# Key rows of the third chunk of attention B: from a DRAM round trip to TensorE, and its scores eight slots earlier

## Chip, cores and metric

One Trainium2 chip, 8 NeuronCores, one launch. Each core runs the same program on its own inputs; nothing is exchanged between cores. The metric is the device time in microseconds (us) of the slowest core. The time of before is the median of three runs.

## What is computed

The input x is 2 batches of 1024 tokens with 128 features. Four residual layers follow each other: attention A, a routed block, attention B, the routed block again. In the reference's own words, shortened:

```python
x = x + attn_a(layernorm(x), Wq, bq, Wk, bk, Wv, bv, rel_emb)
x = x + ffn(layernorm(x), ...)
x = x + attn_b(layernorm(x), key, value, in_proj_weight, out_proj_weight)
x = x + ffn(layernorm(x), ...)
```

- Attention A has 16 heads of 8 features, a bias per head that depends on the distance of the two tokens (`rel_emb`), and no mask.
- Attention B has 16 heads of 8 features, is causal, and projects its result with `out_proj_weight`; its queries, keys and values all come from its own normalised input.
- In the routed block the kernel computes the layer norms with gain and shift that stand around it (`ln_g`, `ln_b`); it has no routed part.

## The kernel before

**Split.** Cores 0 to 3 take batch 0, cores 4 to 7 batch 1. Attention A is computed in full by every core of a batch; the queries of attention B are divided, 32 of each 128 tokens per core (`OWN`). Queries go in chunks of 256 tokens (`CH` = 4 chunks, c = 0 to 3; `W` = 256), heads in 4 groups of 4 (`GROUPS`).

**Attention A.** There are 16 stages n (4 chunks times 4 groups). A stage has 16 steps (`NS`): for each of 8 key blocks jb and each r of 2, one `("step", n, jb, r)`. A slot is the number of a step, 0 to 255; two slots are a block. A step is two matmuls on TensorE (PE, L730) into one of three ring banks of PSUM, and one exponential of 128x512 on ScalarE (ACT, L1028). `step` on PE waits for the exponential three slots back. After each block comes `weigh` (PE, L782, 8 matmuls) of the block before it. The row maxima that the exponentials need come from 16 `("score", ...)` units per stage, one matmul each on PE (L693), reduced on VectorE (DVE, L1220); they are made one to two stages ahead. The last ones, of stage 15, lie in slots 214 to 229. `combine` and `maxima` bring the maxima of a stage into the queries, for late stages through DRAM (L521, L526 on the queue of SP). `turn` and `empty` take a stage's result out.

**Attention B, chunk c.** It begins when attention A has finished chunk c. In this order: layer norms, `yT`, `kq` (keys and queries, L815 and L816), `split` (three bf16 parts of them, on GpSimd (POOL), L1497 to L1503), `qrows` (places the queries of all heads, PE L839, ACT L1076), key rows (below), and for each of 8 head pairs p: `bscore` (PE L857 and mask L858), its maximum (DVE L1330), its exponential (ACT L1091), `bT` (the transposes on PE, L867, and the copy out, L1099 on ACT or L1338 on DVE), for each group `bweigh` (PE L879, ACT L1107), then `bturn` (L888), `battT` (L894), `project` (L899), `ln_out`. Chunk c has 256 (c + 1) keys.

**Key rows.** `bscore` reads `k2b`, in which each head's keys stand in six slots of rows. For chunks 0 to 2, `store_kb` (item `kstore`, six DMAs, L533) writes the parts to DRAM and `load_kb` (item `kload`, two DMAs, L541) reads them back placed. For chunk 3 they are placed on the chip: `("krows", c, i)`, i = 0 to 3, is 6 matmuls of 256 columns on PE (L839, `make_rows`) for two head pairs, and one 128x512 evacuation, for odd i on ACT (L1065), for even i on DVE (L1321).

**Order.** `program()` lays all items out in one list, `PROGRAM`. Every engine goes through this list in order and does its own part of each item; nothing overtakes. `at(slot, item)` puts an item behind the step of that slot. For a chunk c of attention B the slots are counted from 16 `DONE[c]` (192 for c = 2): `AT_STEP` for the preparation, `B_FROM[c] + int(B_APART[c] * i)` for the i-th item of `attend_b(c)`, all rounded up to odd. For c = 2 this gave `qrows` in slot 219, `kload` in 221, the first `bscore` in 229.

**PSUM banks.** Four banks (`WORK`, 0 to 3) serve all units but steps and weighs. They are handed out in rotation when the list is made; `bscore` and `bT` with more than 512 keys (c = 2 and 3) take two neighbouring banks. `BEFORE[unit]` names the units that held these banks last, and PE waits in `begin` until they are evacuated.

A few lines that say how a unit waits:

```python
def begin(unit):
    for before in BEFORE[unit]:
        wait_taken(pe, before)
    return ps_of(unit)

def exp_b(unit):
    _, c, p = unit
    act.wait_ge(bmax_made, PAIRS * c + p + 1)
```

Of the kernel before, what the change touches and what calls it, by code (L numbers as in the profile page):

```python
# [25 lines left out]
BF16 = mybir.dt.bfloat16  # L26
# [10 lines left out]
H = 16  # L37
# [3 lines left out]
OWN = P // SHARE  # L41
CB = 2
CH = NB // CB
W = CB * P
QB = CB * OWN
GH = 4
GROUPS = H // GH
PAIRS = H // 2
NG = CH * GROUPS
NS = 2 * NB  # L50
# [14 lines left out]
SLOTS = len(Q_SLOTS)  # L65
ROWS = SLOTS * DH
# [10 lines left out]

AT_STEP = {"ln_x": 7, "ln_keys": 9, "ln_done": 13, "yT": 17, "kq": 19, "vb": 21, "split": 19, "kstore": 23, "qrows": 27,
           "kload": 29}

B_FROM, B_APART = (35, 51, 36), (1.1, 1.7, 1.02)

DONE = (7, 8, 12, 16)

# [38 lines left out]
def program():  # L123

    extra = {}

    def at(slot, *items):
        extra.setdefault(slot, []).extend(items)

    for n in range(NG):  # L130
        s0 = NS * n
        if n + 1 < NG:
            later = score_units(n + 1)[early(n + 1):]
            slots = min(len(later), 11)
            for i, unit in enumerate(later):
                at(s0 + i * slots // len(later), unit)
            at(s0 + slots - 1, ("combine", n + 1))
            at(s0 + slots + 3, ("maxima", n + 1))
        if n + 2 < NG:
            units = score_units(n + 2)[:early(n + 2)]  # L140
            for i, unit in enumerate(units):
                at(s0 + slots + (NS - slots) * i // len(units), unit)
        if n > 0:
            at(s0 + 4, ("turn", n - 1))

    for c in range(CH - 1):
        s0 = NS * DONE[c]
        for what, slot in AT_STEP.items():
            at(s0 + slot | 1, (what, c))
        for i, item in enumerate(attend_b(c)):  # L150
            at(s0 + B_FROM[c] + int(B_APART[c] * i) | 1, item)
    at(7, *cuts("q1"))
    first, ahead = score_units(0), score_units(1)[:early(1)]
    out = [("ln_in",), ("keysT", 0), ("xT", 0), ("ln_in_late",), ("k", 0), ("cast", "k0", 0), ("q", 0)]
    out += [("remain", "k0", 0), ("keysT", 1), ("cast", "k0", 1), ("remain", "k0", 1), ("remain", "q0", 0), ("cast", "q0", 1)]
    out += [("remain", "q0", 1), ("v", 0), ("k", 1), ("akrows", 0, 0), ("cast", "k1", 0), ("remain", "k1", 0)]
    out += [("aqrows", 0), ("akrows", 1, 0)] + first[:2] + [("cast", "k1", 1), ("remain", "k1", 1), ("aqrows", 1)]
    out += [("tcast", 0, 0), ("tcast", 0, 1), ("tremain", 0, 0), ("tremain", 0, 1)] + first[2:5] + [("akrows", 0, 1)]
    out += first[5:6] + [("akrows", 1, 1)] + first[6:8] + [("xT", 1), ("tcast", 1, 0)] + first[8:10] + [("v", 1), ("tcast", 1, 1)]
    out += [("tremain", 1, 0), ("tremain", 1, 1)] + first[10:13]  # L160
    out += [("q", 1)] + first[13:] + [("combine", 0)] + ahead + [("warm", 8), ("maxima", 0), ("warm", 3)]
    behind = []
    for n in range(NG):
        for jb in range(NB):
            for r in range(2):
                slot = NS * n + 2 * jb + r
                out.append(("step", n, jb, r))
                out += extra.pop(slot, ())
            behind.append((n, jb))
            if len(behind) > LAG:  # L170
                out += weigh(*behind.pop(0))
    for n, jb in behind:
        out += weigh(n, jb)
    rest = [item for slot in sorted(extra) for item in extra[slot]]
    c = CH - 1
    out += [("turn", NG - 1)] + rest + [("warm", 30)]
    out += [(what, c) for what in ("ln_x", "ln_keys", "ln_done", "yT", "kq", "vb", "split")]
    out += [("warm", 10), ("qrows", c), ("krows", c, 0), ("krows", c, 1)]
    last = attend_b(c)
    return out + last[:1] + [("krows", c, 2)] + last[1:2] + [("krows", c, 3)] + last[2:]  # L180
# [6 lines left out]
def attend_b(c):  # L187

    out = []
    ahead = 2 if c == CH - 1 else 1  # L190
    for p in range(PAIRS + ahead):
# [18 lines left out]
def by_scalar(unit):  # L210

    if unit[0] == "krows":
        return unit[2] % 2 == 1
    if unit == ("kq", CH - 1):
        return False
    if unit[0] == "keysT":
        return unit[1] == 0
    if unit[0] == "bT":
        return unit[1] < CH - 1 or unit[2] % 2 == 0
    return unit[0] in ON_SCALAR  # L220


def banks_of(unit):

    if unit[0] in ("bscore", "bT"):
        return 2 if W * (unit[1] + 1) > HALF else 1
    return 1
# [21 lines left out]
def layers(nc, x_in, wq, bq, wk, bk, wv, bv, rel, in_projT, out_projT, ln_g, ln_b, own_in, mask_in, out):  # L249
    with ExitStack() as ctx:  # L250
# [30 lines left out]
        own = sb("own", [P, OWN])  # L281
        mask_f = sb("mask_f", [P, W])
        mask = sb("mask", [P, W], BF16)
        ident = sb("ident", [P, P])
# [22 lines left out]
        probs = [sb(f"probs{i}", [P, 2, HALF]) for i in range(BUFS)]  # L307
        outT = [sb(f"outT{i}", [P, W]) for i in range(2)]
        inv = sb("inv", [P, CB, GH])
# [3 lines left out]

        yT = sb("yT", [P, W + QB])
        x_own = [sb(f"x_own{i}", [QB, E]) for i in range(2)]
        kq_f = sb("kq_f", [P, W + QB])
        kq_rest = sb("kq_rest", [P, W + QB])
# [21 lines left out]
        q_rows = nc.dram_tensor("q_rows", (GROUPS, GH, TILE, T), BF16).ap()  # L339
        k_rows = nc.dram_tensor("k_rows", (GROUPS, GH, TILE, T), BF16).ap()  # L340
        m_rows = nc.dram_tensor("m_rows", (NG, 3, 2, 2, CB, P), BF16).ap()
        kb_rows = nc.dram_tensor("kb_rows", (CH - 1, H, ROWS, W), BF16).ap()
        rel_f_rows = nc.dram_tensor("rel_f_rows", (H, RPAD), F32).ap()
        rel_p_rows = nc.dram_tensor("rel_p_rows", (H, 3, RPAD), BF16).ap()

# [51 lines left out]
        kb_stored = sem("kb_stored")  # L397
        kb_loaded = sem("kb_loaded")
# [5 lines left out]
        stored = sem("stored")  # L404
# [12 lines left out]
        def wait_made(engine, unit):  # L417
            engine.wait_ge(unit_made, UNIT[unit] + 1)
# [26 lines left out]
        def _(sp):  # L445
# [96 lines left out]

            def store_out(c):
                sp.wait_ge(rows_out, c + 1)
                sp.dma_start(out[c], x_own[c % 2][:, :]).then_inc(stored, 16)


# [55 lines left out]
        def _(pe):  # L603
# [239 lines left out]
            def make_bscore(unit):  # L843
                _, c, p = unit
                ps = begin(unit)
                if p == 0:

                    wait_taken(pe, ("qrows", c))
                    if c == CH - 1:
                        pe.wait_ge(q2b_lower, 1)  # L850
                    pe.wait_ge(kb_loaded, 32 * min(c + 1, CH - 1))
                if c == CH - 1 and p % 2 == 0:
                    wait_taken(pe, ("krows", c, p // 2))
                keys = W * (c + 1)
                for k0 in range(0, keys, HALF):
                    k1 = min(k0 + HALF, keys)
                    nc.tensor.matmul(ps[:, k0:k1], q2b[c % 2][:, p, :], k2b[:, p, k0:k1], start=True, stop=True)  # L857
                end(nc.tensor.matmul(ps[:, W * c:keys], ident_b[:, :], mask[:, :], start=False, stop=True,  # L858
                                     skip_group_check=True))
# [272 lines left out]
        def _(dve):  # L1132
# [162 lines left out]
            def cut_kq(c):  # L1295

                wait_made(dve, ("kq", c))
                wait_made(dve, ("qrows", c - 1))
                dve.wait_ge(kb_stored, 16 * SLOTS * c)
                whole = ps_of(("kq", c))[:, 0:W + QB]  # L1300
                then_own(nc.vector.tensor_copy(kq_parts[0][:, :], whole))
                wait_own()
                nc.vector.tensor_tensor(kq_rest[:, :], whole, kq_parts[0][:, :], ALU.subtract).then_inc(unit_used, 1)
                wait_taken(dve, ("kq", c))
                then_own(nc.vector.tensor_copy(kq_parts[1][:, :], kq_rest[:, :]))
                wait_own()
                nc.vector.tensor_tensor(kq_parts[2][:, :], kq_rest[:, :], kq_parts[1][:, :], ALU.subtract)\
                  .then_inc(kq_split, 1)
# [74 lines left out]
            for item in PROGRAM:  # L1383
                what = item[0]
# [24 lines left out]
        def _(pool):  # L1409
# [81 lines left out]
            def split(c):  # L1491

                wait_taken(pool, ("kq", c))
                if c:
                    wait_made(pool, ("qrows", c - 1))
                    pool.wait_ge(kb_stored, 16 * SLOTS * c)
                then_own(nc.gpsimd.tensor_copy(kq_parts[0][:, :], kq_f[:, :]))  # L1497
                wait_own()
                then_own(nc.gpsimd.tensor_tensor(kq_rest[:, :], kq_f[:, :], kq_parts[0][:, :], ALU.subtract))
                wait_own()  # L1500
                then_own(nc.gpsimd.tensor_copy(kq_parts[1][:, :], kq_rest[:, :]))
                wait_own()
                nc.gpsimd.tensor_tensor(kq_parts[2][:, :], kq_rest[:, :], kq_parts[1][:, :], ALU.subtract)\  # L1503
                  .then_inc(kq_split, 1)
# [142 lines left out]
```

## Time and profile before

| | us |
|---|---|
| median of 3 runs (lowest, highest) | 330.56 (329.0, 332.19) |
| the profiled run | 327.56 |
| its span, first to last instruction, slowest core | 325.6 (cores: 324.3 to 325.6) |
| PE busy | 288.2 (88%) |
| DVE busy | 241.0 (74%) |
| ACT busy | 221.0 (68%) |
| POOL busy | 81.5 (25%) |

Times within the span are counted from its first instruction. The profiled run lies 2.0 us above its span. Busy time is the union of an engine's instructions; PE's weight loads are counted apart.

### The profile page before, as it was taken

How to read it: one execution, taken by the hardware profiler on the slowest of the kernel's cores; microseconds unless marked ns; L12 is line 12 of the kernel's file. 1: busy time of each engine (PE TensorE's matmuls, PEld its weight loads, DVE VectorE, ACT ScalarE, POOL GpSimd, SP SyncE). 2: the span in 40 equal slices, each digit the busy share in tenths (PEclk: the TensorE clock that was granted, in tenths of full speed). 3: DMA queues.
4: the chain of work that ended last, by engine and by line, in shares of the span. 5: the costliest groups of instructions: out<-in, count | busy, mean ns of one | idle time of the engine just before them, and what ended most of it. 6: DMA issues, size and time to landing. Idle time of an engine off the chain costs nothing.

```text
span 325.6 us, 8602 instructions; the slowest of 8 cores (324.3 to 325.6 us)
## 1 busy us (share of the span) xinstructions
PE 288.2 (88%) x3338; PEld 128.1 (39%) x3338; DVE 241.0 (74%) x599; ACT 221.0 (68%) x438; POOL 81.5 (25%) x174
## 2 busy tenths in 40 slices
PE   6788899998999899899999988988997888898982
PEld 2523333332333233334444433433632444355661
DVE  6479967896998898897977879889687222436862
ACT  4685648676875875857779966887687888413850
POOL 6448150463381101125140101030311000210000
PEclk9999999999999999999799999999999999999998
DMA  3652964859431010000304000000022000000000
GB/s 95 79 150 67 173 192 145 164 151 181 122 92 33 18 30 5 27 2 18 84 9 93 3 4 4 5 2 3 2 60 47 3 2 2 6 0 2 2 2 4
DMA packets 18589, 16.94 MB, mean 52 GB/s; under 512 B 2954, under 2 KB 15218, under 8 KB 18550
## 3 DMA queue, kind: packets, MB, share of 16 engines
q1 hardware_dynamic: 18550, 16.41, 21.8%
q8 instruction: 26, 0.43, 0.6%
q14 instruction: 13, 0.11, 0.1%
HBM read 12.17 MB, written 4.23 MB: 50 GB/s over the span
## 4 chain that ended last, share of the span: by engine, by line
PE 43%; DVE 23%; issue 17%; ACT 10%; POOL 5%; DMA 1%; POOLq 0%; SPq 0%; ACTq 0%; DVEq 0%
DVE row_max L1220 12%; PE work L782 11%; PE work L730 7%; PE work L693 7%; ACT probs L1028 4%; PE work L763 3%; DVE work L1227 2%; DVE minus_bmax L1330 2%; PE work L867 2%; PE work L752 2%; PE work L879 2%; DMA x<-in_L_attn_a_x 1%; DVE stats L1147 1%; PE work L857 1%; ACT outT L1035 1%
## 5 line engine op out<-in xcount | busy, mean ns | idle before, releaser
L1028 ACT ACTIVATE probs<-work 128x512 f32<-128x512 f32 x256 | 140.7, 603 | 43.4 <-PE work L730 17.7
L1220 DVE TENSOR_REDUCE row_max<-work 128x1 f32<-128x512 f32 (+1 forms) x240 | 142.9, 631 | 26.1 <-PE work L693 25.6
L693 PE MATMUL work<-k,q 51*128 51x512 bf16 x256 | 80.7, 384 | 4.8 <-DVE row_max L1220 1.6
L730 PE MATMUL work<-q,k 51*128 51x256 bf16 x512 | 84.6, 274 | 0.3 <-ACT probs L1028 0.3
L782 PE MATMUL work<-probs,v_aug 128*9 128x256 f32 x1024 | 80.3, 383 | 3.1 <-ACT outT L1035 2.2
L730 PEld LDWEIGHTS work<-q,k 51*128 51x128 bf16 x512 | 28.7, 94 | 63.9 <-ACT probs L1028 29.9
L1330 DVE TENSOR_REDUCE minus_bmax<-work 128x1 f32<-128x256 f32 (+3 forms) x32 | 26.1, 818 | 16.7 <-PE work L858 12.4
L1478 POOL TENSOR_TENSOR x<-x,att 128x64 f32<-128x64 f32 x15 | 4.8, 319 | 107.2 <-DVE att L1258 94.0
L1227 DVE CUSTOM_DVE_ANT_1 work<-work,hankel 128x512 f32<-128x512 f32 (+2 forms) x48 | 26.6, 561 | 4.7 <-PE work L693 4.7
L782 PEld LDWEIGHTS work<-probs,v_aug 128*9 128x9 f32 x1024 | 16.3, 88 | 33.4 <-issue 18.1
L693 PEld LDWEIGHTS work<-k,q 51*128 51x128 bf16 x256 | 22.2, 93 | 15.9 <-DVE row_max L1220 5.2
L1424 POOL TENSOR_TENSOR rstd<-var_eps,minus_half 128x2 f32<-128x2 f32 (+2 forms) x14 | 10.4, 745 | 66.5 <-DVE var_eps L1157 54.6
L1091 ACT ACTIVATE xT<-work,minus_bmax 128x256 f32<-128x256 f32 (+3 forms) x16 | 12.7, 796 | 12.2 <-DVE minus_bmax L1330 12.2
L904 PE MATMUL work<-k2b 128*128 128x512 bf16 x65 | 17.0, 419 | 1.7 <-POOL k2b L1507 1.7
L857 PE MATMUL work<-k2b,q2b 128*128 128x512 bf16 (+1 forms) x48 | 14.1, 349 | 4.8 <-ACT xT L1091 2.3
L1091 ACT ACTIVATE xT_keys<-work,minus_bmax 128x256 f32<-128x256 f32 (+3 forms) x16 | 12.8, 802 | 6.9 <-DVE minus_bmax L1330 6.4
L867 PE MATMUL work<-ident,xT_keys 128*128 128x128 f32 x80 | 11.9, 279 | 2.3 <-ACT xT L1091 1.4
L763 PE MATMUL work<-band_p,ident_b 64*64 64x512 bf16 (+1 forms) x216 | 13.2, 348 | 0.0
L867 PE MATMUL work<-ident,xT 128*128 128x128 f32 x80 | 11.9, 280 | 1.0 <-ACT xT L1091 0.6
L867 PEld LDWEIGHTS work<-ident,xT_keys 128*128 128x128 f32 x80 | 8.7, 141 | 5.1 <-ACT xT L1091 2.4
L904 PEld LDWEIGHTS work<-k2b 128*128 128x128 bf16 x65 | 6.7, 106 | 10.0 <-issue 3.0
L867 PEld LDWEIGHTS work<-ident,xT 128*128 128x128 f32 x80 | 8.7, 141 | 4.0 <-ACT xT L1091 0.9
(166 smaller groups left out, 344.1 us busy)
## 6 DMA issues: line engine op xcount, KB each, us to landing
hankel<-rel_f_rows SPq DMA_DIRECT2D x4, 1024.0 KB, 11.5
band_p<-rel_p_rows SPq DMA_DIRECT2D x12, 216.0 KB, 5.5
q<-q_rows SPq DMA_DIRECT2D x14, 102.0 KB
k<-k_rows SPq DMA_DIRECT2D x6, 204.0 KB
kb_rows<-kq_parts SPq DMA_DIRECT2D x18, 64.0 KB, 2.0
k2b<-kb_rows SPq DMA_DIRECT2D x6, 192.0 KB, 3.5
k_rows<-parts SPq DMA_DIRECT2D x6, 128.0 KB
q_rows<-parts SPq DMA_DIRECT2D x6, 128.0 KB, 3.7
```

The lines of the kernel that those rows point to most:

```text
L693: end(nc.tensor.matmul(ps[:, :], q2[rows, 2 * g + h // 2, q0:q0 + P], k2[rows, 2 * g + h // 2, HALF * kh:HALF * (kh + 1)], start=True, sto ...
L730: last = nc.tensor.matmul(dst[:, p], k2[rows, 2 * g + p, P * jb:P * (jb + 1)], q2[rows, 2 * g + p, W * c:W * (c + 1)], start=(p == 0), sto ...
L763: last = nc.tensor.matmul(dst[keys, :, 0:P * blocks], ident_b[mine, mine], band_p[g % 2][mine, :, part, at:at + P * blocks], start=False, ...
L782: last = nc.tensor.matmul(acc[32 * h:32 * h + VW, 0:W], v_aug[:, jb, GH * g + h, :], probs[at % BUFS][:, r, W * p:W * (p + 1)], start=(jb ...
L857: nc.tensor.matmul(ps[:, k0:k1], q2b[c % 2][:, p, :], k2b[:, p, k0:k1], start=True, stop=True)
L867: last = nc.tensor.transpose(ps[:, P * jb:P * (jb + 1)], probs_b[p % 2][:, P * jb:P * (jb + 1)], ident[:, :])
L904: nc.tensor.matmul(ring[i % RING][:, :], zeros[:, 0:P], zeros[:, 0:HALF], start=True, stop=True)
L1028: nc.scalar.activation(probs[at % BUFS][:, r, :], ring[s % RING][:, :], ACT.Exp).then_inc(exp_made, 1)
L1091: nc.scalar.activation(probs_b[p % 2][:, 0:keys], ps_of(unit)[:, 0:keys], ACT.Exp, bias=minus_bmax[:, c % 2, p:p + 1]).then_inc(unit_moved, 1)
L1220: last = nc.vector.tensor_reduce(maxima[:, kh:kh + 1], ps[:, 0:near], AX.X, ALU.max)
L1227: last = nc.vector.tensor_tensor_reduce(out=far, in0=far, in1=bias, scale=1.0, scalar=LOWEST, op0=ALU.add, op1=ALU.max, accum_out=maxima[: ...
L1330: nc.vector.tensor_reduce(minus_bmax[:, c % 2, p:p + 1], ps_of(unit)[:, 0:W * (c + 1)], AX.X, ALU.max, negate=True).then_inc(bmax_made, 1)
```

## The change

The keys of chunk 2 are no longer stored to and loaded from DRAM: four `krows` units are put behind the steps of slots 219, 221, 225 and 229 (27, 29, 33, 37 from 192). The items of `attend_b(2)` begin in slot 221 in place of 229, 1.25 slots apart in place of 1.02. Of the eight `bT` of chunk 2, those with odd p are evacuated by DVE in place of ACT. `store_out` waits for the outputs before its own to have landed. The other waits are adapted.

```diff
+STORED = 2
+KROWS_AT = (27, 29, 33, 37)
-B_FROM, B_APART = (35, 51, 36), (1.1, 1.7, 1.02)
+B_FROM, B_APART = (35, 51, 29), (1.1, 1.7, 1.25)
...
     for c in range(CH - 1):
         s0 = NS * DONE[c]
         for what, slot in AT_STEP.items():
-            at(s0 + slot | 1, (what, c))
+            if c < STORED or what not in ("kstore", "kload"):
+                at(s0 + slot | 1, (what, c))
+        if c >= STORED:
+            for i, slot in enumerate(KROWS_AT):
+                at(s0 + slot, ("krows", c, i))
...
     if unit[0] == "bT":
-        return unit[1] < CH - 1 or unit[2] % 2 == 0
+        return unit[1] < CH - 2 or unit[2] % 2 == 0
...
-        kb_rows = nc.dram_tensor("kb_rows", (CH - 1, H, ROWS, W), BF16).ap()
+        kb_rows = nc.dram_tensor("kb_rows", (STORED, H, ROWS, W), BF16).ap()
...
             def store_out(c):
                 sp.wait_ge(rows_out, c + 1)
+                if c:
+                    sp.wait_ge(stored, 16 * c)
...
-                    pe.wait_ge(kb_loaded, 32 * min(c + 1, CH - 1))
-                if c == CH - 1 and p % 2 == 0:
+                    pe.wait_ge(kb_loaded, 32 * min(c + 1, STORED))
+                if c >= STORED and p % 2 == 0:
                     wait_taken(pe, ("krows", c, p // 2))
...
                 wait_made(dve, ("qrows", c - 1))
-                dve.wait_ge(kb_stored, 16 * SLOTS * c)
+                wait_made(dve, ("krows", c - 1, GROUPS - 1))
...
-                    pool.wait_ge(kb_stored, 16 * SLOTS * c)
+                    pool.wait_ge(kb_stored, 16 * SLOTS * min(c, STORED))
```

The order of the list from slot 219 on and the banks, as the two versions hand them out (a bscore or bT of chunk 2 has a pair of banks):

| slot | before | after |
|---|---|---|
| 219 | qrows (bank 3) | qrows (3), krows 0 (0) |
| 220, 221 | a score in each, kload | a score in each (1; 2), krows 1 (3), bscore 0 (0, 1) |
| 222, 223 | a score in each | a score in each (2; 3), bscore 1 (0, 1), bT 0 (2, 3) |
| 224, 225 | a score in each | a score in each (0; 1), krows 2 (2), bscore 2 (0, 1) |
| 226, 227 | a score in each | a score in each (2; 3), bT 1 (0, 1), bscore 3 (2, 3) |
| 228, 229 | a score in each, turn 13, bscore 0 (0, 1), bscore 1 (2, 3) | a score in each (0; 2), turn 13 (1), krows 3 (3), bT 2 (0, 1), bweigh 0 (2) |
| 231 | bT 0, bscore 2 | bscore 4 (0, 1) |
| 233 | maxima 15, bT 1, bscore 3 | maxima 15 (2), bT 3 (0, 1), bscore 5 (2, 3) |
| 235 | bT 2, bweigh 0 | bT 4 (0, 1) |
| 237 | bscore 4, bT 3 | bweigh 1 (2), bscore 6 (0, 1) |
| 239 | bscore 5, bT 4 | bT 5 (2, 3), bscore 7 (0, 1) |
| 241 | bweigh 1, bscore 6 | bT 6 (2, 3) |
| 243 | bT 5, bscore 7 | bT 7 (0, 1), bweigh 2 (2) |
| 245 | bT 6, bT 7 | bweigh 3 (0); turn 14 in 244 |
| 247 | bweigh 2, bweigh 3 | bturn, battT |
| 249 | bturn, battT | project, ln_out |
| 251, 253 | project, ln_out; ln_out_done | ln_out_done (251) |

Up to slot 218 the lists differ in `kstore` alone. Behind slot 255 they have the same items, on other banks.

## Rows read from the trace of the kernel before

**Rows 1.** The page, part 1: busy us (share of the span) and instructions of each engine.
```profile
PE 288.2 (88%) x3338; PEld 128.1 (39%) x3338; DVE 241.0 (74%) x599; ACT 221.0 (68%) x438; POOL 81.5 (25%) x174
```

**Rows 2.** Windows, whole core: stretch, length, busy (count), TensorE's granted clock, DMA.
```profile
240.50:249.50 9.00, 7.51 (x82) 2.45 (x79) 8.59 (x21) 6.45 (x14) 1.59 (x5) 1.00 0.25 49
249.50:258.80 9.30, 7.25 (x113) 3.80 (x109) 2.73 (x3) 8.28 (x14) 0.43 (x2) 1.00 0.02 5
258.80:277.30 18.50, 16.12 (x281) 8.57 (x277) 4.80 (x8) 15.68 (x30) 0.32 (x1) 1.00 0.01 2
```

**Rows 3.** Timeline, slots 220 to 228: start, duration, engine, line, what, [idle before].
```profile
240.52 0.28 PE L730 MATMUL work<-q,k 51*128 51x256 bf16 x1
241.36 3.24 ACT L1028 ACTIVATE probs<-work 128x512 f32<-128x512 f32 x6
241.61 0.28 PE L730 MATMUL work<-q,k 51*128 51x256 bf16 x1
241.92 5.46 DVE L1220 TENSOR_REDUCE row_max<-work 128x1 f32<-128x512 f32 x9
```

**Rows 4.** Timeline: the load of the key rows, the first scores, step 230.
```profile
242.64 1.03 SPq L541 DMA_DIRECT2D k2b<-kb_rows  x2
247.86 0.49 PE L857 MATMUL work<-k2b,q2b 128*128 128x512 bf16 x2 [1.20 <-DVE att L1258]
248.41 0.50 PE L857 MATMUL work<-k2b,q2b 128*128 128x512 bf16 x2
249.50 0.40 PE L730 MATMUL work<-q,k 51*128 51x256 bf16 x4
```

**Rows 5.** DMA issues of 228 to 262 us: queue, count, size, us to landing.
```profile
k2b<-kb_rows SPq DMA_DIRECT2D x2, 192.0 KB, 3.7
```

**Rows 6.** Timeline: one round of scores, maximum, exponential, next scores; step 236.
```profile
258.82 0.40 PE L730 MATMUL work<-q,k 51*128 51x256 bf16 x4
259.28 0.50 PE L857 MATMUL work<-k2b,q2b 128*128 128x512 bf16 x2
259.92 0.96 DVE L1330 TENSOR_REDUCE minus_bmax<-work 128x1 f32<-128x768 f32 x1 [3.31 <-PE work L858]
260.91 0.90 ACT L1091 ACTIVATE xT<-work,minus_bmax 128x768 f32<-128x768 f32 x1 [0.58 <-DVE minus_bmax L1330]
261.87 0.50 PE L857 MATMUL work<-k2b,q2b 128*128 128x512 bf16 x2 [0.45 <-ACT xT L1091]
```

**Rows 7.** Timeline: PE's items back to back, slots 245 to 247.
```profile
271.30 0.82 PE L867 MATMUL work<-ident,xT_keys 128*128 128x128 f32 x6
272.05 0.62 PE L782 MATMUL work<-probs,v_aug 128*9 128x256 f32 x8
272.61 0.40 PE L730 MATMUL work<-q,k 51*128 51x256 bf16 x4
272.93 0.86 PE L879 MATMUL work<-qk_f,vB 128*9 128x64 f32 x48
273.61 0.85 PE L879 MATMUL work<-rest,vB 128*9 128x64 f32 x48
```

**Rows 8.** Lines of 255 to 326 us: busy us, mean ns of one.
```profile
L1338 DVE COPY rest<-work 128x1024 f32<-128x1024 f32 x2 | 2.5, 1226 | 1.4 <-PE work L867 1.4
L1321 DVE CAST k2b<-work 128x512 bf16<-128x512 f32 x2 | 1.4, 686 | 0.0
```

**Rows 9.** Timeline: a krows unit of chunk 3 on PE, and what follows.
```profile
297.52 0.82 PE L839 MATMUL work<-kq_parts,parts 128*128 128x256 bf16 x6
298.17 0.59 PE L857 MATMUL work<-k2b,q2b 128*128 128x512 bf16 x2
```

**Rows 10.** Lines with shapes apart, ACT, 232 to 282 us: copies of bT.
```profile
L1099 ACT ACTIVATE rest<-work 128x768 f32<-128x768 f32 x4 | 3.1, 812 | 0.0
```

**Rows 11.** Timeline: step 250, and the last copy of attention A (`empty` 15).
```profile
277.32 0.40 PE L730 MATMUL work<-q,k 51*128 51x256 bf16 x4
281.80 0.39 ACT L1035 ACTIVATE outT<-work 128x256 f32<-128x256 f32 x1 [0.74 <-PE work L782]
```

## The prediction

> **What bounds the kernel now.** I read the page's busy shares first: PE 88%, DVE 74%, ACT 68% [rows 1]. No engine is full, so I looked at stretches of the whole-core windows. Slots 220 to 229 (240.5 to 249.5 us) are DVE's: 8.59 of 9.00 us busy [rows 2], with row maxima back to back, nine in 5.46 us, 0.61 each [rows 3]. From slot 230 to the end of attention A, ACT leads: 8.28 of 9.30 us, then 15.68 of 18.50, PE close behind with 7.25 and 16.12 [rows 2]. The reader should see two regimes: first VectorE's queue, then ACT and PE together. The change moves work of attention B from the second into the first.
>
> Then the timeline, for what starts the first scores. They begin at 247.86 and waited last for DVE (turn 13, whose bank they take) [rows 4]. The load of the key rows was issued in 242.64 to 243.67 and lands 3.7 us after an issue [rows 4, 5], so by 247.4 at the latest. The DRAM trip is not what ends this wait; it is hidden by 0.5 us or more. What the change offers is therefore not the trip itself but the earlier start and ACT's relief.
>
> **Unit prices.** On PE, from start to start: two steps with their two scores and the weigh 1.09 (240.52 to 241.61, ring full) [rows 3]; weigh 0.56, two bare steps 0.32, a bweigh 0.68, a bT 0.75 [rows 7]; a bscore 0.44 and its maximum 0.64 after its start, which leaves about 0.2 between the issue of the last matmul and DVE; maximum 0.96; exponential 0.90; next bscore on the same banks 0.06 after that. So one round on one pair of banks is 2.59 us (259.28 to 261.87) [rows 6]. A krows unit takes PE 0.65 (297.52 to 298.17) and is ready for evacuation 0.2 later [rows 9]; its cast on DVE is 0.69 [rows 8]. A 512-step exponential is 3.24/6 = 0.54 [rows 3]. A bT copy of 768 columns is 0.81 on ACT [rows 10]. On DVE the trace of before has none of 768: 0.69 for 512 and 1.23 for 1024 [rows 8] bound it, and I take the middle, 0.95, close to the maximum of 768 with 0.96 [rows 6].
>
> **Sums by engine, first.** ACT loses four copies (-3.2) and gains two krows (+1.2): -2.0. DVE gains 4 x 0.95 and 2 x 0.69: +5.2. PE gains 4 x 0.65 = +2.6, up to 4 x 0.82 = 3.3 by the whole row [rows 9]. From 240.5 to 277.3 PE was busy 30.9 of 36.8 us [rows 2]. With the same gaps the change would cost 2.6 us; to gain, it has to close PE gaps of more than that, out of 5.9.
>
> **The walk, slots 220 to 229.** Every engine works in list order, so I follow who holds the bank. krows 0 stands before step 220 on PE: +0.65. Its cast enters DVE's queue where the nine maxima began, 241.9, and ends at 242.6; the maximum of slot 220's score ends at 243.2. bscore 0 takes both banks: PE 243.3, 4.6 us earlier than before. Maximum to 244.9, exponential to 245.8, and bscore 1, on the same pair, at 245.9, one round later. Its exponential ends at 248.4. The score of slot 224 has the same bank, and so PE stands from 247.7 to 248.5 with the steps, weighs and exponentials behind it. ACT then copies bT 0 (to 249.1); krows 2 follows on its bank (249.2 to 249.85); DVE reduces the scores of 224 and 225 until 250.1 and bscore 2 starts at 250.2, again on the first pair. DVE: cast of krows 2 to 250.8, maximum 2 to 251.8; ACT's exponential to 252.7; PE: bT 1 to 253.5, bscore 3 behind it. DVE now copies bT 1 (0.95, to 254.65) ahead of maximum 3 (to 255.6), the exponential ends at 256.5, and the score of slot 229 waits for that bank: 256.6. Then the rest of step 229, krows 3, bT 2, bweigh 0 and the weigh: 0.33 + 0.65 + 0.73 + 0.68 + 0.55 = 2.9. Step 230 starts at 259.5; before it was at 249.50 [rows 4]. So 10.0 us late, but with bscore 0 to 3, bT 0 to 2 and bweigh 0 behind it, which before had only at step 236, 258.82 [rows 6].
>
> **From slot 230 on.** At equal state of attention B the new kernel is 0.7 us late and has three more blocks of attention A left, at ACT's 1.09 each: +4.0. Walked through in the same way: bscore 4 to 7 at 259.9, 263.7, 268.0 and 270.6 (round on one pair for 4 and 6, and ACT's exponentials of the steps in between), bturn at 278.5, step 248 at 280.7. Before stood there at 277.32, at step 250, with one block less left [rows 11]: 3.4 + 1.1 = +4.5. The three copies saved on ACT here (2.4 us) are in the walk; they are lost in ACT's own waits of 1 to 1.7 us for maxima 5, 6 and 7, since DVE copies bT 3 and bT 5 ahead of two of them. I take +4.5.
>
> **Edits at nothing.** Six stores and two loads leave SP's queue; the maxima of stage 14 go out some 1 us earlier, but PE stands for a bank then, not for them. Maxima 15 go out at slot 233 as before, and their readers start nearly 10 us later, so their trip through DRAM stays covered. `store_out`'s wait is for an output of a chunk before, landed long ago; behind it on SP stands nothing due. POOL's wait is the same number for c = 2. `cut_kq`'s wait is for krows 3, over 30 us old. Behind slot 255 the items are the same on other banks, none later freed: the 43.8 us from 281.80 to the end [rows 11] stay; I allow 0.3 either way.
>
> **Open prices.** The time from a freed bank to PE's start: 0.06 where the round shows it, at most the 0.2 that PE's end takes to reach DVE [rows 6]; some eight such steps in the chain: 0 to +1.1. The DVE copy: two in the chain, 0.26 each way. krows on PE 0.65 to 0.82: +0.7. If ACT's relief comes through in full: -2.4. Together +1.5 to +6.8.
>
> **A rule to weigh.** PE here starts bscore 0 and 1 of before 0.55 apart (247.86, 248.41), on two pairs of banks [rows 4], and scores on one pair 2.59 apart [rows 6]; the new list puts bscore 0, 1 and 2 all on banks 0 and 1. The Trainium skill, Perfetto Trace Analysis, Optimizing Tensor Performance, says that independent matmul groups should rotate through different banks, so that one's evacuation overlaps the next one's matmuls; the trace agrees, and by that rule alone two gaps would grow by 2.0 each, +4.1 beside the +4.5 of the walk.
>
> **The rivals.**
> - *Only PE's added work counts* (the waits on banks are absorbed as now): PE +2.6 at the same gaps: 330.56 + 2.6 = 333.2. For it: PE and ACT are both near full. Against: the walk finds waits of 0.7 to 0.9 us in places that before have none.
> - *ACT and PE fill up* (the other side, faster). From slot 230 on, half the rounds are gone and ACT has 2.4 us less, so PE's gaps close: 30.9 + 2.6 = 33.5 in place of 36.8 us, -3.3: 327.3. It decides from where PE idles less than 3.3 us in the stretch. For it: PE's gaps in 249.5 to 258.8 are 2.1 us [rows 2], waits for rounds. Against: the new gaps in slots 220 to 229 alone are about 4.
> - *The removed trip pays.* If bscore 0 was really held by the load and everything moved with it, the gain would be the 4.6 us of its earlier start: 326.0. Against: the last release was DVE's, and scores don't lead the steps. The Trainium skill, DMA: Bandwidth & Descriptors, Anatomy of one DMA, gives a fixed cost of about 2.0 us per DMA, by which an exposed store and load would save an estimated 4 us; the trace has them covered.
> - *The stalls repeat*: the maximum of a bscore waits behind row maxima in slots 222 to 228 once more per round (0.6 each, four times), +2.4 on top: 337.5.
>
> **Numbers.** The profiled run would go from 327.56 to 332.1 (span 325.6 to 330.1). The median lies 3.0 above the profiled run; I add the difference to the median: 330.56 + 4.5 = 335.1. Chances: the walk 0.55 (its own range 332 to 337.5), PE's work alone or near no change 0.22, stalls repeat 0.10, fill-up 0.08, the trip 0.05. A measurement of this kernel can't tell less than 1% (3.3 us) from no change. Faster by over 1%: part of the last two, 0.10. Within 1%, up to 333.9: rival one and the lower tail of the walk, 0.25. Slower: 0.65. The range 329.5 to 339 leaves out most of the last two rivals and the far end of the stalls.
>
> **What the new profile would show.** First bscore at about 243.3, the next at 245.9; PE idle before the score of slot 224 (L693) until ACT's exponential L1091; step 230 some 10 us later than before; ACT idle for L1330 in slots 233 to 241; the tail unchanged. Wrong it would be if the exponentials of ACT run on during the bscore rounds, so that step 230 comes less than 7 us late, or if the stretch behind it shortens by more than 6 us.

## The result and the profile after

| | before | after |
|---|---|---|
| median of 19 runs each, same chip (lowest, highest), us | 329.29 (327.97, 332.52) | 332.91 (331.65, 345.12) |
| ratio, 95% interval | | 1.0122 (1.0096 to 1.0147) |
| the profiled run, its span | 327.56, 325.6 | 332.27, 330.5 |

The ratios count fast executions alone; in the one of 345.12 us, two cores ran with a granted clock of 0.91 and took 343 us.

The change costs 1.2%, 3.2 to 4.8 us by the interval (4.0 by the ratio). Medians tell of all cores and runs, the profile of one execution, so below I also give a length of one stretch: from the start of `qrows` of chunk 2 on PE to the last copy of attention A (`empty` 15). Before it is 42.63 us on the slowest core (239.17 to 281.80, five of the other cores 42.60 to 42.64, two 43.2); after it is 47.12 (239.89 to 287.01, six others 47.11 to 47.12, one 47.84). That is +4.5. The three odd cores had a granted clock of 0.96 over this stretch, the others 1.00, so lengths are compared between cores at 1.00. Lines of kernel.py stand eight higher after: L738 is the step, L701 the score, L1036 its exponential, L1228 the row maximum, L847 `qrows` and `krows`, L865 `bscore`, L1338 its maximum, L1099 its exponential, L875 `bT`, L1107 and L1346 its copies on ACT and DVE. E2, E8 and E10 have the line numbers of before, E6 those of after plus two (L867 is its `bscore`).

The page of the changed kernel, part 1, beside [rows 1]:

```profile
span 330.5 us, 8641 instructions; the slowest of 8 cores (328.6 to 330.5 us)
PE 288.3 (87%) x3347; PEld 129.9 (39%) x3362; DVE 246.1 (74%) x605; ACT 219.3 (66%) x436; POOL 81.6 (25%) x174
```

DVE has 5.1 us more and ACT 1.7 us less, as summed ahead (5.2 and 2.0). PE's busy time hardly moved (288.2 to 288.3) although it was given 24 matmuls: busy is a union of modelled ends, the other stretches vary by about as much, and not every matmul left its record (3347 matmuls against 3362 weight loads). From this number alone one would not see where the time went. The stretches show it. Windows of the changed kernel: slots 220 to 229, slots 230 to 247, slots 248 to 255, the tail.

```profile
241.90:260.28 18.38, 13.79 (x171) 7.50 (x170) 13.14 (x23) 11.94 (x21) 1.85 (x7) 1.00 0.01 3
260.28:281.41 21.13, 18.43 (x305) 9.27 (x304) 7.53 (x11) 15.30 (x30) 0.32 (x1) 1.00 0.01 3
281.41:287.01 5.60, 4.89 (x62) 1.35 (x58) 1.69 (x7) 4.24 (x8) 0.62 (x1) 1.00 0.02 6
287.01:330.50 43.49, 32.99 (x454) 22.37 (x459) 24.52 (x47) 16.28 (x24) 2.77 (x4) 0.98 0.01 2
```

The same slots of the kernel before:

```profile
240.52:249.50 8.98, 7.49 (x82) 2.45 (x79) 8.57 (x21) 6.43 (x14) 1.59 (x5) 1.00 0.25 49
249.50:274.82 25.32, 21.71 (x373) 11.64 (x370) 6.99 (x9) 22.65 (x40) 0.74 (x3) 1.00 0.01 3
281.80:325.60 43.80, 33.72 (x459) 22.44 (x459) 24.53 (x47) 16.31 (x24) 2.77 (x4) 0.98 0.01 2
```

In slots 220 to 229 PE stood for 1.5 us before and 4.6 us after, and VectorE, 95% busy before, is at 71%: now no engine leads there, everyone waits in turn. In slots 230 to 247 ACT was the leader before (22.65 of 25.32 us) and is idle for 5.8 of 21.1 us after. The granted clock on these cores is 1.00 in these stretches before and after, and 0.98 in both tails; the clock has no part in the +4.5. The tail is shorter by 0.3 us.

The rounds, in the timeline of the changed kernel (start, duration, engine, line, what, idle before and what ended it):

```profile
239.89 1.53 PE L847 MATMUL work<-kq_parts,parts 128*128 128x64 bf16 x30
242.65 0.68 DVE L1329 CAST k2b<-work 128x512 bf16<-128x512 f32 x1
243.25 1.27 DVE L1228 TENSOR_REDUCE row_max<-work 128x1 f32<-128x512 f32 x2
244.24 0.27 PE L865 MATMUL work<-k2b,q2b 128*128 128x256 bf16 x1 [0.97 <-DVE row_max L1228]
244.66 0.96 DVE L1338 TENSOR_REDUCE minus_bmax<-work 128x1 f32<-128x768 f32 x1
245.65 0.90 ACT L1099 ACTIVATE xT<-work,minus_bmax 128x768 f32<-128x768 f32 x1 [1.71 <-DVE minus_bmax L1338]
246.61 0.50 PE L865 MATMUL work<-k2b,q2b 128*128 128x512 bf16 x2 [0.90 <-ACT xT L1099]
248.24 0.90 ACT L1099 ACTIVATE xT_keys<-work,minus_bmax 128x768 f32<-128x768 f32 x1 [0.72 <-DVE minus_bmax L1338]
249.20 0.39 PE L701 MATMUL work<-k,q 51*128 51x512 bf16 x1 [0.57 <-ACT xT_keys L1099]
251.01 0.48 PE L865 MATMUL work<-k2b,q2b 128*128 128x512 bf16 x2 [0.29 <-DVE row_max L1228]
252.64 0.90 ACT L1099 ACTIVATE xT<-work,minus_bmax 128x768 f32<-128x768 f32 x1 [1.82 <-DVE minus_bmax L1338]
254.51 0.96 DVE L1346 COPY qk_f<-work 128x768 f32<-128x768 f32 x1 [0.70 <-PE work L875]
255.38 0.95 DVE L1338 TENSOR_REDUCE minus_bmax<-work 128x1 f32<-128x768 f32 x1
256.36 0.90 ACT L1099 ACTIVATE xT_keys<-work,minus_bmax 128x768 f32<-128x768 f32 x1 [1.58 <-DVE minus_bmax L1338]
257.32 0.39 PE L701 MATMUL work<-k,q 51*128 51x512 bf16 x1 [0.83 <-ACT xT_keys L1099]
260.28 0.40 PE L738 MATMUL work<-q,k 51*128 51x256 bf16 x4
```

Read it as one chain. bscore 0 waits for the row maximum in the brackets; its maximum holds the exponential; the exponential holds bscore 1, on the same banks; its exponential holds the score of slot 224; bscore 2 waits for the row maxima of slots 224 and 225; and so on to the score of slot 229, which waits for the exponential of bscore 3, and that for a maximum that stands behind the copy of bT 1 (254.51). The first matmul of bscore 0 has no record on this core; on core 0, where it has, bscore 1 starts 2.58 us after bscore 0 (243.24 to 245.82). This answers to [rows 6], with the row maxima of [rows 3] now in between. Step 230 starts 20.39 us after `qrows`, before 10.33 [rows 4].

And behind it, the maxima that ACT waits for while it has nothing else. The changed kernel, DVE and ACT, for maximum 5 with the copy ahead of it, and ACT for maxima 6 and 7:

```profile
264.11 0.96 DVE L1346 COPY rest<-work 128x768 f32<-128x768 f32 x1 [1.90 <-PE work L875]
264.98 0.95 DVE L1338 TENSOR_REDUCE minus_bmax<-work 128x1 f32<-128x768 f32 x1
265.96 0.90 ACT L1099 ACTIVATE xT_keys<-work,minus_bmax 128x768 f32<-128x768 f32 x1 [1.72 <-DVE minus_bmax L1338]
270.23 0.90 ACT L1099 ACTIVATE xT<-work,minus_bmax 128x768 f32<-128x768 f32 x1 [0.60 <-DVE minus_bmax L1338]
272.83 0.90 ACT L1099 ACTIVATE xT_keys<-work,minus_bmax 128x768 f32<-128x768 f32 x1 [0.72 <-DVE minus_bmax L1338]
```

### The profile page after: what moved, and what is told of

Read it like the earlier page. It is cut to its first block, busy times and chain, and to the rows that moved or that the text cites. A ratio compares the mean times of both kernels' runs of the same rounds, so it can differ in the third digit from the quotient of the medians.

```text
span 330.5 us, 8641 instructions; the slowest of 8 cores (328.6 to 330.5 us)
## 1 busy us (share of the span) xinstructions
PE 288.3 (87%) x3347; PEld 129.9 (39%) x3362; DVE 246.1 (74%) x605; ACT 219.3 (66%) x436; POOL 81.6 (25%) x174
## 4 chain that ended last, share of the span: by engine, by line
PE 45%; DVE 23%; issue 16%; ACT 9%; POOL 5%; DMA 2%; POOLq 0%; SPq 0%; ACTq 0%; DVEq 0%
PE work L790 12%; DVE row_max L1228 11%; PE work L738 7%; PE work L701 7%; PE work L771 4%; ACT probs L1036 3%; DVE minus_bmax L1338 3%; PE work L875 2%; DVE work L1235 2%; PE work L760 2%; PE work L887 2%; DMA x<-in_L_attn_a_x 2%; DVE stats L1155 1%; PE work L865 1%; ACT xT L1099 1%
## 5 line engine op out<-in xcount | busy, mean ns | idle before, releaser
L1036 ACT ACTIVATE probs<-work 128x512 f32<-128x512 f32 x256 | 140.7, 601 | 45.1 <-PE work L738 18.3
L1228 DVE TENSOR_REDUCE row_max<-work 128x1 f32<-128x512 f32 (+1 forms) x240 | 143.2, 631 | 28.4 <-PE work L701 28.0
L701 PE MATMUL work<-k,q 51*128 51x512 bf16 x256 | 80.3, 384 | 6.7 <-DVE row_max L1228 2.1
L738 PE MATMUL work<-q,k 51*128 51x256 bf16 x512 | 85.3, 274 | 0.3 <-ACT probs L1036 0.3
L738 PEld LDWEIGHTS work<-q,k 51*128 51x128 bf16 x512 | 29.0, 94 | 64.5 <-issue 30.3
L1338 DVE TENSOR_REDUCE minus_bmax<-work 128x1 f32<-128x256 f32 (+3 forms) x32 | 26.2, 818 | 10.0 <-PE work L866 9.7
L701 PEld LDWEIGHTS work<-k,q 51*128 51x128 bf16 x256 | 22.2, 93 | 17.6 <-DVE row_max L1228 5.3
L1432 POOL TENSOR_TENSOR rstd<-var_eps,minus_half 128x2 f32<-128x2 f32 (+2 forms) x14 | 10.4, 745 | 63.1 <-DVE var_eps L1165 51.1
L1099 ACT ACTIVATE xT<-work,minus_bmax 128x256 f32<-128x256 f32 (+3 forms) x16 | 12.7, 794 | 13.4 <-DVE minus_bmax L1338 13.4
L1099 ACT ACTIVATE xT_keys<-work,minus_bmax 128x256 f32<-128x256 f32 (+3 forms) x16 | 12.8, 797 | 10.7 <-DVE minus_bmax L1338 10.2
L912 PE MATMUL work<-k2b 128*128 128x512 bf16 x62 | 15.7, 405 | 2.0 <-POOL k2b L1515 1.7
L865 PE MATMUL work<-k2b,q2b 128*128 128x512 bf16 (+1 forms) x37 | 11.0, 337 | 5.8 <-ACT xT L1099 2.8
L875 PE MATMUL work<-ident,xT_keys 128*128 128x128 f32 x80 | 12.0, 281 | 3.5 <-ACT xT L1099 2.6
L875 PE MATMUL work<-ident,xT 128*128 128x128 f32 x80 | 11.8, 279 | 0.2 <-ACT qk_f L1107 0.2
L875 PEld LDWEIGHTS work<-ident,xT_keys 128*128 128x128 f32 x80 | 8.6, 141 | 6.7 <-ACT xT L1099 3.8
L875 PEld LDWEIGHTS work<-ident,xT 128*128 128x128 f32 x80 | 8.8, 141 | 2.7 <-issue 1.1
```

What stands on the lines that cost most here:

```text
L701: end(nc.tensor.matmul(ps[:, :], q2[rows, 2 * g + h // 2, q0:q0 + P], k2[rows, 2 * g + h // 2, HALF * kh:HALF * (kh + 1)], start=True, sto ...
L738: last = nc.tensor.matmul(dst[:, p], k2[rows, 2 * g + p, P * jb:P * (jb + 1)], q2[rows, 2 * g + p, W * c:W * (c + 1)], start=(p == 0), sto ...
L875: last = nc.tensor.transpose(ps[:, P * jb:P * (jb + 1)], probs_b[p % 2][:, P * jb:P * (jb + 1)], ident[:, :])
L912: nc.tensor.matmul(ring[i % RING][:, :], zeros[:, 0:P], zeros[:, 0:HALF], start=True, stop=True)
L1036: nc.scalar.activation(probs[at % BUFS][:, r, :], ring[s % RING][:, :], ACT.Exp).then_inc(exp_made, 1)
L1099: nc.scalar.activation(probs_b[p % 2][:, 0:keys], ps_of(unit)[:, 0:keys], ACT.Exp, bias=minus_bmax[:, c % 2, p:p + 1]).then_inc(unit_moved, 1)
```

## The experiments

All times against the kernel before, on the same chip for each row; E5 to E10 ran on another chip than E1 to E4, so rows are compared by their ratios. Differences in us are the ratio times about 329. E4, E6 and E8 rest on 4 executions each, the others on 10 or more. "Length" is the one defined above, on the cores whose granted clock was 1.00 over it. None leaves work out but E5 and E9, which say what.

| kernel | ratio (95% interval) | us | length, against 42.62 |
|---|---|---|---|
| after | 1.0122 (1.0096 to 1.0147) | +4.0 | 47.1: +4.5 |
| E1 key rows on chip alone | 1.0026 (0.9998 to 1.0055) | +0.9 | 44.4: +1.8 |
| E2 shared copies alone | 0.9982 (0.9951 to 1.0013) | -0.6 | 42.5 to 42.7: -0.1 to +0.1 |
| E3 after, late start | 1.0035 (1.0009 to 1.0061) | +1.2 | 44.3, two cores 44.5: +1.6 to +1.9 |
| E4 after, copies on ACT | 1.0102 (1.0069 to 1.0135) | +3.4 | 46.7: +4.0 |
| E5 after, four short maxima | 1.0035 (1.0008 to 1.0063) | +1.2 | 45.1: +2.5 |
| E6 after, bank pairs in turns | 1.0151 (1.0108 to 1.0194) | +5.0 | 48.8: +6.2 |
| E7 after, start in slot 225 | 1.0082 (1.0056 to 1.0108) | +2.7 | 45.0, one core 46.2: +2.4 |
| E8 before, early start alone | 1.0220 (1.0170 to 1.0270) | +7.2 | none at 1.00; 49.8 to 51.1: +7.1 to +8.5 |
| E9 late start, four short maxima | 0.9994 (0.9973 to 1.0014) | -0.2 | 43.0: +0.4 |
| E10 before, two shared copies | 1.0013 (0.9985 to 1.0041) | +0.4 | 42.5 to 42.7: -0.2 to +0.1 |

**E1, the key rows alone.** The changed kernel with two parts undone:

```diff
-B_FROM, B_APART = (35, 51, 29), (1.1, 1.7, 1.25)
+B_FROM, B_APART = (35, 51, 36), (1.1, 1.7, 1.02)
-        return unit[1] < CH - 2 or unit[2] % 2 == 0
+        return unit[1] < CH - 1 or unit[2] % 2 == 0
```

> The key rows of chunk 2 placed on the chip, first scores at slot 36 of the stretch and copies of bT all on ScalarE as before. My theory (early rounds queue on one bank pair and on VectorE) has most of the +4.0 us of the change in the early start, and expects here only the added work: PE 4 x 0.65 = 2.6 us and two casts of 0.69 on VectorE in VectorE's stretch: +1.5 to +2.6 us against before. The rival that PE's added work explains the whole change expects +3.5 us or more. The rival that the removed DRAM trip pays expects a gain.

Measured +0.9 us, not told apart from none, and +1.8 in the length; the median lies below what I expected, the length inside it. Either way it isn't the 4 us of the change, and there is no gain: taking the trip through DRAM away pays nothing. The first scores even come later, 250.53 - 240.06 = 10.5 us after `qrows` against 8.7 before, since they wait for the row maximum of slot 229, and the krows and their casts stand ahead of that:

```profile
240.06 1.53 PE L847 MATMUL work<-kq_parts,parts 128*128 128x64 bf16 x30
250.53 0.49 PE L865 MATMUL work<-k2b,q2b 128*128 128x512 bf16 x2 [0.62 <-DVE row_max L1228]
284.46 0.38 ACT L1043 ACTIVATE outT<-work 128x256 f32<-128x256 f32 x1 [0.74 <-PE work L790]
```

**E2, the shared copies alone.** Before, with

```diff
-        return unit[1] < CH - 1 or unit[2] % 2 == 0
+        return unit[1] < CH - 2 or unit[2] % 2 == 0
```

> Before, with the four odd bT copies of chunk 2 on VectorE. ScalarE leads the stretch behind slot 229 and loses 3.2 us of copies there. My theory: a copy on VectorE stands ahead of the next maximum in two or three of the rounds, so only part of it comes back: -0.5 to -2 us. Rival (ScalarE sets the pace alone): -2.5 to -3.2 us. Rival (nothing): 0.

Nothing that can be told from zero, and a length the same within 0.15 us, although ACT led this stretch in before and lost 3.2 us of copies. What it got in their place, in the timeline of E2:

```profile
255.88 0.96 DVE L1338 COPY qk_f<-work 128x768 f32<-128x768 f32 x1 [1.90 <-PE work L867]
256.75 0.95 DVE L1330 TENSOR_REDUCE minus_bmax<-work 128x1 f32<-128x768 f32 x1
257.74 0.90 ACT L1091 ACTIVATE xT_keys<-work,minus_bmax 128x768 f32<-128x768 f32 x1 [1.72 <-DVE minus_bmax L1330]
```

The same exponential in the kernel before:

```profile
256.64 0.90 ACT L1091 ACTIVATE xT_keys<-work,minus_bmax 128x768 f32<-128x768 f32 x1 [1.00 <-DVE minus_bmax L1330]
```

The copy takes 0.8 off ACT, and then stands in front of the maximum that ACT needs next: ACT idles 1.72 us in place of 1.00, and the exponential comes no earlier (17.6 us after `qrows` at 240.11, before 17.5). In this round the time is the same, whoever copies.

**E3, the late start.** The changed kernel with `B_FROM` 36 and `B_APART` 1.02 for chunk 2.

> The changed kernel with the first scores back at slot 36, 1.02 apart (key rows on the chip and shared copies kept). My theory: the early start is what costs, so this is 2 to 4 us faster than the changed kernel, 0 to +2 us against before. Rival (PE's added work explains the change): it stays at +3.5 us or more. Rival (the early start gains, and the rest costs): slower than the changed kernel.

+1.2 us: the early start is 2.9 of the 4.0 us (2.6 to 2.9 of 4.5 in the length). The rival that PE's added work makes all of the time falls here: this kernel has all of that work. With E1 it also says that the key rows on the chip are the rest, some 1.7 of the 4.5 us of length. The timeline of E3:

```profile
238.68 1.53 PE L847 MATMUL work<-kq_parts,parts 128*128 128x64 bf16 x30
249.36 0.27 PE L865 MATMUL work<-k2b,q2b 128*128 128x256 bf16 x1 [0.82 <-DVE row_max L1228]
283.19 0.38 ACT L1043 ACTIVATE outT<-work 128x256 f32<-128x256 f32 x1 [0.74 <-PE work L790]
```

**E4, copies back on ACT.** The changed kernel with `bT` shared only for the last chunk.

> The changed kernel with all bT copies of chunk 2 back on ScalarE. The copy of bT 1 no longer stands ahead of maximum 3 on VectorE (0.95 us earlier), but ScalarE has four copies of 0.81 more. My theory, in which rounds and not ScalarE's sum set the pace: within 1 us of the changed kernel. Rival (ScalarE sets the pace): 2.4 us slower than the changed kernel or more.

Within 0.6 us of the changed kernel, so ACT's sum does not set the pace. In the length it is 0.5 us faster on the seven cores at full clock (46.65 to 46.68 against 47.12): with the early start the shared copies cost a little, which fits the copy of bT 1 ahead of maximum 3 (254.51), though no run moves that copy alone. The slowest core of this profile, at a granted clock of 0.96, has 47.36 and hides that.

**E5, shorter maxima.** This takes the row maximum of head pairs 0 to 3 of chunk 2 over 256 of its 768 keys; the softmax subtracts that number and is the same function of its input.

```diff
-                nc.vector.tensor_reduce(minus_bmax[:, c % 2, p:p + 1], ps_of(unit)[:, 0:W * (c + 1)], AX.X, ALU.max,
+                seen = W if c == CH - 2 and p < 4 else W * (c + 1)
+                nc.vector.tensor_reduce(minus_bmax[:, c % 2, p:p + 1], ps_of(unit)[:, 0:seen], AX.X, ALU.max,
```

> The changed kernel, in which the maxima of the first four head pairs of chunk 2 are taken over 256 of the 768 keys (the exponentials then use another number to subtract; all else is the same). Each maximum is some 0.53 us shorter. My theory: all four lie in the one chain of rounds that holds up slots 221 to 229, so this is 1.5 to 2.2 us faster than the changed kernel. Rival (PE's work and the steps set the time, VectorE is covered): 0 to 0.5 us.

2.9 us faster than the changed kernel by the ratios, whose intervals leave more than a us either way, so more than expected is not shown; the length is 2.0 us shorter, which is 4 x 0.5 and inside the expectation. What VectorE saves in the rounds comes out in full, on an engine that was busy 71% of that stretch. On core 0, where every matmul has its record, the second round starts 2.05 us after the first (242.50 to 244.55; 2.58 in the changed kernel). The slowest core shows the same 0.5, with the first matmul of bscore 0 missing in both kernels (1.84 here, 2.37 there):

```profile
244.31 0.27 PE L865 MATMUL work<-k2b,q2b 128*128 128x256 bf16 x1 [0.97 <-DVE row_max L1228]
246.15 0.50 PE L865 MATMUL work<-k2b,q2b 128*128 128x512 bf16 x2 [0.36 <-ACT xT L1099]
285.08 0.38 ACT L1043 ACTIVATE outT<-work 128x256 f32<-128x256 f32 x1 [0.74 <-PE work L790]
```

**E9, the same in the kernel with the late start,** as a control.

> The kernel with the late start (first scores in slot 229, key rows on the chip, shared copies), with the same four maxima of chunk 2 over 256 of 768 keys. There no row maxima compete with the rounds, and pairs 0 and 1 have their own banks. My theory: the saving is smaller than the 2.9 us that it brought with the early start: 0.5 to 1.5 us against the late start, which stood at +1.2 against before. Rival (a shorter maximum is worth the same wherever the rounds lie): 2.5 us or more.

0.41% or 1.4 us faster than E3 (length 43.0 against 44.3 to 44.5, so 1.3 to 1.5): as expected less than the 2.0 of length with the early start, but not nothing. The length of a round counts in the late stretch as well; early, more of it comes through.

**E6, bank pairs in turns.** The changed kernel, where banks are handed out so that pair p's scores lie on banks 0 and 1 for even p, 2 and 3 for odd p:

```diff
         _next += _next % banks_of(_u)
+        if _u[0] == "bscore" and _u[1] == CH - 2:
+            _next += (_next - 2 * _u[2]) % WORK
```

> The changed kernel with the bank pairs of chunk 2's scores taking turns (even pairs on banks 0 and 1, odd on 2 and 3). My theory says the queue on VectorE is as long as the wait on the bank: the odd scores then wait for two row maxima behind the maximum before them, and the score of slot 224 still stands on the bank of scores 1: within 1 us of the changed kernel. Rival (it is the shared pair alone): 2 us or more faster than the changed kernel, towards 4.

Not faster; 1.0 us slower by the ratios (5.0 against 4.0, the intervals overlap), 1.7 us in the length, which is more than the 1 us that I expected. In the timeline of E6 the second score waits for VectorE in place of ACT, 1.25 us in place of 0.90, and the third 0.84 us for the cast of krows 2, where it waited 0.29 for a row maximum:

```profile
242.92 0.27 PE L867 MATMUL work<-k2b,q2b 128*128 128x256 bf16 x1 [0.97 <-DVE row_max L1230]
245.65 0.48 PE L867 MATMUL work<-k2b,q2b 128*128 128x512 bf16 x2 [1.25 <-DVE row_max L1230]
248.23 0.39 PE L703 MATMUL work<-k,q 51*128 51x512 bf16 x1 [0.57 <-ACT xT_keys L1101]
250.60 0.50 PE L867 MATMUL work<-k2b,q2b 128*128 128x512 bf16 x2 [0.84 <-DVE k2b L1331]
```

So the single shared pair is not the cause. All four banks are in use by things that need VectorE, and the maximum of bscore 0 stands in its queue ahead of the row maxima that would free the other pair. On core 0, step 230 comes 21.3 us after `qrows` in place of 20.4, and behind it bscore 7 waits 1.05 us for a copy of `bT` on VectorE where it waited 0.30 for ACT. No run had more banks, so what the rounds would cost with banks free is open.

**E7, a start between.** `B_FROM` 33, `B_APART` 1.1, so that two scores fall into slots 221 to 229.

> The changed kernel with the first scores in slot 225 (33 of the stretch) and 1.1 slots apart: two rounds in place of four share slots 221 to 229 with the row maxima. My theory: between late and early start, 1 to 2.5 us faster than the changed kernel. Rival (a single wait at the first scores costs it all): as the changed kernel.

+2.7 us, between +1.2 (E3: no round ahead of the score of slot 229) and +4.0 (four rounds there): the cost grows with the number of rounds among the row maxima. By the length it does not grow evenly: two rounds add 0.7 us to E3's 44.3, four add 2.8.

**E8, the early start alone.** Before, with `B_FROM` 29 and `B_APART` 1.25, key rows by DRAM.

> Before, with only the first scores in slot 221 and 1.25 apart; key rows still by DRAM, bT copies on ScalarE. The load lands at about 247.4 us of the span of before, so PE stands from slot 221 on until then: 3.5 us later than the first scores of the changed kernel, without its krows work on PE (2.6 us) and VectorE (1.4 us). I expect +4 to +7 us against before. Rival (the early start itself gains, the placing on chip costs): +1 us or less.

+7.2 us, a little over what I expected. The load, hidden in before, is bare as soon as the scores are asked for early:

```profile
249.01 0.80 PE L857 MATMUL work<-k2b,q2b 128*128 128x512 bf16 x2 [7.18 <-DMA k2b<-kb_rows]
```

PE's long wait has a second price here. After it, TensorE's granted clock is at the lower of its two levels, 1.2 in place of 2.4 GHz. Windows of E8, the stretch of the wait's end and what follows:

```profile
246.00:248.00 2.00, 0.00 (x0) 0.00 (x0) 0.00 (x0) 0.00 (x0) 0.00 (x0) 0.65 0.78 180
250.00:252.00 2.00, 1.96 (x15) 0.51 (x14) 1.38 (x2) 0.95 (x2) 0.00 (x0) 0.50 0.00 0
254.00:256.00 2.00, 1.66 (x17) 0.53 (x17) 0.58 (x2) 1.93 (x3) 0.00 (x0) 1.00 0.00 0
```

The weigh behind bscore 0 took 1.04 us there, against 0.62 at full clock. So the +7.2 holds the wait and the slower matmuls behind it, and no run parts them. Placing the keys on the chip is what an early start needs: against E4, which also leaves all copies on ACT, E8 is 3.8 us dearer. The early start itself gains nothing.

**E10, two copies shared.** Before, with bT of pairs 5 and 7 of chunk 2 on DVE.

> Before, with two bT copies of chunk 2 (pairs 5 and 7) on VectorE in place of four. If the copies ahead of the early maxima eat what ScalarE saves, two late ones bring as much as four: -0.3 to -1.2 us against before. Rival (the gain goes with the number of copies): half of what four brought (-0.6), so -0.3.

No effect that can be measured; the upper end of what I expected (-0.3) lies inside the interval, the lower (-1.2) doesn't. With E2 it says that relieving ACT of these copies gives at most a few tenths. No kernel of these beats before by more than its interval.

## Why the prediction came out as it did

The time was in the range and on the forecast side, 1.2% against the 1.4% forecast.

- **The walk.** `qrows` starts 0.72 us later in the profile after than in the one before, ahead of any change. Taken off, forecast and measurement compare as follows: forecast 245.9 for bscore 1, measured 246.61 - 0.72 = 245.9; 250.2 for bscore 2, 251.01 - 0.72 = 250.3; step 230 at 259.5, 260.28 - 0.72 = 259.6; step 248 at 280.7, 281.41 - 0.72 = 280.7. The last copy of attention A was +4.5 by the walk and is +4.5. The path that the walk follows, and not only its sum, is the one in the trace.
- **The price without a row.** The DVE copy of 768 columns, taken as 0.95 between two bounds, is 0.96. The steps above, which reckon 0.06 or less from a freed bank to PE, come out within 0.1 us, so the lower bound held.
- **ACT's relief.** That it would be lost is shown by E2, E4 and E10. Its waits for maxima 5, 6 and 7 were forecast as 1 to 1.7 us; they are 1.72, 0.60 and 0.72, so two of the three were taken too long, and the sum held all the same. That the shared copies cost 0.5 us with the early start (E4) was in the walk only as the 0.95 ahead of maximum 3.
- **PE's added work.** The rival priced at +2.6 was too dear: E1 and E3 have the work and give +0.9 and +1.2 (length +1.8 and +1.6 to +1.9). So some of the 2.6 us must have gone into gaps of PE that I had held fixed; which, I have not shown. It did not change the outcome, but here "same gaps plus new work" was an upper estimate.
- **From profile to median.** I added 4.5 us to a median of 330.56. In the comparison before stood at 329.29, and the change moved it by 4.0 by the ratio (3.2 to 4.8). The difference of 2.2 us between 335.1 and 332.91 is 1.3 of base and some 0.9 of size; 0.3 of that is a tail of 43.49 in place of 43.80, in one profile each. The rest stays open.
- **The bank rule.** The gaps between scores on one pair were priced at +4.1, close to the result, but for the wrong reason: E6 rotates the scores and gains nothing. The rule weighed there is of the Trainium skill (Perfetto Trace Analysis, Optimizing Tensor Performance): rotation over other banks overlaps evacuation with the next matmuls. The trace agrees with it where the other banks are free in time (bscore 0 and 1 of before, 0.55 us apart [rows 4]); in E6 their evacuation hangs on the same VectorE queue, and they are 2.9 apart on core 0. E5 shows that the length of the round through VectorE counts.
- **The hidden trip.** Right: E1 takes it away and nothing is gained; E8 uncovers it, and PE waits 7.18 us. The Trainium skill (DMA: Bandwidth & Descriptors, Anatomy of one DMA) has a fixed cost of about 2.0 us per DMA, stated there for DMAs that GpSimd issues; carried over to these, which SP issues, an exposed pair costs an estimated 4 us. In the trace of before the six stores of 64 KB landed 2.0 us after their issue (median) and the loads of 192 KB 3.7 us, so this pair would cost more than that estimate; it is not on the path of before.

## What to carry to other kernels

When engines walk one common list in order, a chain of matmul, maximum, exponential, matmul costs its whole round (2.6 us here) to everything behind it in the list; moving it earlier, among work that uses the same reducing engine and the same banks, puts the round on the path even where no engine is full. Before moving it, count the rounds and ask for each which unit behind it stands on its bank or in its queue; before relieving an engine, see what it will wait for next. A shorter step inside the round (E5) pays where relief of the busiest engine (E2) does not.

## What the runs showed that I had not expected

- The stretch between two marks repeats within 0.02 us on most cores (47.11 or 47.12 on seven of eight), while the start of the stretch varies by 1.9 us between them (238.04 to 239.89). Such a length tells changes of 0.5 us in a single profile, where the medians of 19 runs leave 1.6 us of interval. It has to be read on all cores: a core whose granted clock is 0.96 over the stretch has 0.7 us more, and the slowest core is often that one. A few cores at 1.00 differ too (E3 by 0.25, E7 by 1.2 us), for a reason that I have not found.
- Relieving ACT by 3.2 us, in a stretch where it was busy 89% of the time, left the length the same within 0.15 us (E2).
- Removing the DRAM trip delayed the first scores by 1.8 us (E1), behind the krows on PE and their casts on VectorE.
- After PE had waited 7.18 us for the load in E8, the granted clock stood at 0.50 for the matmuls that came next.
